# Operands of the routing and norm steps placed in the preparing PSUM bank, in a fused macaron block

**Profile.** How to read it: one execution, slowest core, us unless ns; L and a number is a source line. 1 busy time by engine, 2 the same in 40 slices (tenths; PEclk the granted TensorE clock), 3 DMA queues, 4 the chain that set the end, 5 groups by cost and what they waited for, 6 DMA issues and landing times. The chain is left out here.

```text
span 1968.7 us, 30196 instructions
## 1 busy us (share of the span) xinstructions
PE 1789.5 (91%) x9600; PEld 1088.5 (55%) x9600; DVE 1497.0 (76%) x2379; ACT 1230.1 (62%) x1914; POOL 891.2 (45%) x878
## 2 busy tenths in 40 slices
PE   5999999999987888888888888888799999999999
PEld 3677777777762333333333333333377778777777
DVE  5767776877758888888888888888367876877674
ACT  4556456555545777777777777776556556555654
POOL 4566556555752222222222222221156556656655
PEclk9999999999987999999999999999899999999999
DMA  2000000000020111111111111110000000001000
GB/s 97 22 12 33 22 32 11 32 21 24 19 87 9 52 51 51 52 52 52 51 52 51 51 52 52 46 46 24 28 14 19 22 33 11 32 21 32 11 22 11
DMA packets 42270, 69.59 MB, mean 35 GB/s; under 512 B 8509, under 2 KB 10037, under 8 KB 42165
## 3 DMA queue, kind: packets, MB, share of 16 engines
q1 hardware_dynamic: 37360, 66.20, 10.1%
q0 software_dynamic: 4096, 1.08, 0.3%
q10 hardware_dynamic: 708, 0.98, 0.1%
HBM read 28.36 MB, written 12.58 MB: 21 GB/s over the span
## 5 line engine op out<-in xcount | busy, mean ns | idle before, releaser
L910 POOL TENSOR_TENSOR ffn_hid_low<-ffn_hidden,ffn_hid_high 128x512 fp32r<-128x512 f32 x448 | 580.8, 1298 | 437.8 <-ACT ffn_hid_high L836 436.9
L1465 DVE TENSOR_REDUCE attn_neg_max<-attn_p_score 128x2 f32<-128x1024 f32 x512 | 623.4, 1223 | 120.1 <-PE attn_p_score L1177 118.1
L1317 ACT ACTIVATE attn_exps<-attn_p_score 128x1024 f32<-128x1024 f32 x512 | 520.3, 1024 | 216.1 <-PE attn_p_score L1163 214.2
L836 ACT ACTIVATE ffn_hid_high<-ffn_hidden 128x512 fp32r<-128x512 f32 x448 | 280.9, 627 | 259.5 <-DVE ffn_hidden L977 257.2
L827 ACT ACTIVATE ffn_silu<-ffn_p_gate 128x512 f32<-128x512 f32 x448 | 264.2, 590 | 209.4 <-PE ffn_p_gate L724 209.2
L970 DVE TENSOR_TENSOR ffn_gated<-ffn_silu,ffn_p_up 128x512 f32<-128x512 f32 x352 | 240.8, 684 | 166.0 <-PE ffn_p_up L724 110.6
L1177 PE MATMUL attn_p_score<-k_pack,q_pack 32*128 32x512 f32 x1024 | 259.4, 506 | 52.9 <-ACT attn_exps L1317 37.4
L1194 PE MATMUL attn_p_o<-attn_exps,values 128*32 128x512 f32 x2048 | 276.4, 611 | 7.7 <-ACT attn_o_raw L1323 2.7
L977 DVE TENSOR_TENSOR ffn_hidden<-ffn_gated,ffn_p_spread 128x512 f32<-128x512 f32 x352 | 241.2, 685 | 18.8 <-PE ffn_p_spread L747 8.7
L1163 PE MATMUL attn_p_score<-q_pack,k_pack 32*128 32x512 f32 x1024 | 253.5, 502 | 1.5 <-DVE attn_neg_max L1465 1.5
L1163 PEld LDWEIGHTS attn_p_score<-q_pack,k_pack 32*128 32x128 f32 x1024 | 94.9, 184 | 264.6 <-issue 235.2
(11 more groups left out here) (182 smaller groups left out, 2190.3 us busy)
## 6 DMA issues: line engine op xcount, KB each, us to landing
q_pack<-attn_q_high SPq DMA_DIRECT2D x32, 256.0 KB
k_pack<-attn_k_high SPq DMA_DIRECT2D x32, 256.0 KB
feed_x_in<-in_x SPq DMA_DIRECT2D x16, 256.0 KB, 2.8
ffn_x_res<-in_x SPq DMA_DIRECT2D x16, 256.0 KB, 3.3
after_ffn<-ffn_x_out SPq DMA_DIRECT2D x16, 256.0 KB, 2.0
attn_x_in<-after_ffn SPq DMA_DIRECT2D x16, 256.0 KB, 2.9
k_pack<-attn_k_low SPq DMA_DIRECT2D x16, 256.0 KB
q_pack<-attn_q_low SPq DMA_DIRECT2D x16, 256.0 KB
```

What stands on the lines that cost most here:

```text
L836: nc.scalar.activation(hid_high[s][0:n, :], hidden[s][0:n, :], ACT.Copy).then_inc(high_ready, 1)
L910: nc.gpsimd.tensor_tensor(hid_low[s][0:n, :], hidden[s][0:n, :], hid_high[s][0:n, :].bitcast(F32), ALU.subtract).then_inc(low_ready, 1)
L1317: nc.scalar.activation(exps[n % len(exps)][:], score_bank("exp", b, n)[:], ACT.Exp, scale=inv_sqrt)\
L1465: V.tensor_reduce(neg_max[g % 2][:, j:j + 2, t], score_bank("max", b, n)[:], AX.X, ALU.max, negate=True).then_inc(max_read, 1)
```

**Old kernel.**

- median of three runs: 1974.21 us
- profiled execution, its own time: 1970.61 us
- its span: 1968.7 us
- granted TensorE clock, mean: 0.986
- TensorE busy: 1789.5 us (91%)
- VectorE busy: 1497.0 us (76%), 2379 instructions
- ScalarE busy: 1230.1 us (62%)
- GpSimd busy: 891.2 us (45%)

**Computes.**

```python
def _L0_ffn_ref(hidden_states, gate_w, w_gate, w_up, w_down, sw_gate, sw_up, sw_down):
    ...
    logits = x.astype(jnp.float32) @ gate_w.astype(jnp.float32).T
    scores = jax.nn.softmax(logits, axis=-1)
    topk_w, topk_i = jax.lax.top_k(scores, K)
    topk_w = topk_w / (topk_w.sum(-1, keepdims=True) + 1e-20) * SCALE
    combine = jnp.zeros((T, E), jnp.float32).at[jnp.arange(T)[:, None], topk_i].set(topk_w)
    g = jax.nn.silu(jnp.einsum('td,edf->etf', x, w_gate)) * jnp.einsum('td,edf->etf', x, w_up)
    expert_out = jnp.einsum('etf,efd->etd', g, w_down)
    y = jnp.einsum('te,etd->td', combine, expert_out).astype(x.dtype)
    return y + _swiglu_mlp(identity, sw_gate, sw_up, sw_down)
...
x = x + 0.5 * _L0_ffn_ref(_layernorm(x, axis=-1), ...)
x = x + _L0_attn_ref(_layernorm(x, axis=-1), ...)
x = x + 0.5 * _L0_ffn_ref(_layernorm(x, axis=-1), ...)
```

**Patch.** The first 448 columns of `p_prep` are seven blocks of 64, the first for the logits as before and six for the wide intermediates of routing, and its last 64 columns are eight blocks of 8 for the narrow ones; names that are never alive together share a block. In the feed-forward's loop, `norm_var` and `route` are called with this bank, and the intermediates named in the two tables are written to it and read from it; the others stay in SBUF. The difference of logits and maximum is formed twice, once in the bank and once in SBUF for ScalarE. The first norm part waits until the combine weights of the pair before have been copied out of the bank. The routing outside the loop (set-up, attention) is called without the bank.

```diff
+    WIDE_IN_BANK = {"z": 1, "z2": 2, "is_second": 3, "second": 4, "chosen": 5, "denominator": 6, "inverse": 3,
+                    "combine": 2, "rest": 1}
+    NARROW_IN_BANK = {"first_rank": 0, "second_rank": 1, "total_inv": 2, "sum2": 3, "sum2_inv": 4,
+                      "mean_sum": 5, "m2": 6, "mean": 7, "var_within": 0}
+
+    def wide(self, name, bank):
+
+        if bank is None or name not in self.WIDE_IN_BANK:
+            return self.small[name][:]
+        at = self.WIDE_IN_BANK[name] * 2 * NT * E
+        return bank[:, at:at + 2 * NT * E].rearrange("p (t e) -> p t e", e=E)
+
+    def narrow(self, name, bank):
+
+        if bank is None or name not in self.NARROW_IN_BANK:
+            return (self.one[name] if name in self.one else self.moment[name])[:]
+        at = 7 * 2 * NT * E + self.NARROW_IN_BANK[name] * 2 * NT
+        return bank[:, at:at + 2 * NT]
+
...
-    def norm_var(self, dve, b, part):
-        V, m = self.nc.vector, self.moment
+    def norm_var(self, dve, b, part, kept=None):
+        V, m = self.nc.vector, lambda name: self.narrow(name, kept)
         even_mean, even_m2, odd_mean, odd_m2 = (self.stats[:, :, i] for i in (1, 2, 4, 5))
         if part == 0:
             dve.wait_ge(self.stats_done, b.half(self.STATS_STEPS, 2))
-            V.tensor_tensor(m["mean_sum"][:], even_mean, odd_mean, ALU.add)
-            V.tensor_tensor(m["mean_diff"][:], even_mean, odd_mean, ALU.subtract)
-            V.tensor_tensor(m["m2"][:], even_m2, odd_m2, ALU.add).then_inc(self.stats_done, 1)
+            if kept is not None:
+                need(dve, self.combine_copied, b.half(1))
+            V.tensor_tensor(m("mean_sum"), even_mean, odd_mean, ALU.add)
+            V.tensor_tensor(m("mean_diff"), even_mean, odd_mean, ALU.subtract)
+            V.tensor_tensor(m("m2"), even_m2, odd_m2, ALU.add).then_inc(self.stats_done, 1)
         if part == 1:
             dve.wait_ge(self.stats_done, b.half(self.STATS_STEPS, 3))
             need(dve, self.shift_ready, b.half(1))
-            V.tensor_scalar(m["mean"][:], m["mean_sum"][:], 0.5, None, ALU.mult)
-            V.scalar_tensor_tensor(m["diff2"][:], m["mean_diff"][:], 0.25, m["mean_diff"][:], ALU.mult, ALU.mult)
-            V.tensor_scalar(m["var_within"][:], m["m2"][:], 1.0 / D, EPS, ALU.mult, ALU.add
+            V.tensor_scalar(m("mean"), m("mean_sum"), 0.5, None, ALU.mult)
+            V.scalar_tensor_tensor(m("diff2"), m("mean_diff"), 0.25, m("mean_diff"), ALU.mult, ALU.mult)
+            V.tensor_scalar(m("var_within"), m("m2"), 1.0 / D, EPS, ALU.mult, ALU.add
                             ).then_inc(self.stats_done, 1)
             dve.wait_ge(self.stats_done, b.half(self.STATS_STEPS, 4))
             need(dve, self.rstd_ready, b.half(1))
-            V.tensor_tensor(m["var_eps"][:], m["diff2"][:], m["var_within"][:], ALU.add).then_inc(self.var_ready, 1)
+            V.tensor_tensor(m("var_eps"), m("diff2"), m("var_within"), ALU.add).then_inc(self.var_ready, 1)
         if part == 2:
             dve.wait_ge(self.rstd_ready, b.half(1, 1))
             need(dve, self.normed, b.count(1))
-            V.scalar_tensor_tensor(m["shift"][:], m["mean"][:], -1.0, m["rstd"][:], ALU.mult, ALU.mult
+            V.scalar_tensor_tensor(m("shift"), m("mean"), -1.0, m("rstd"), ALU.mult, ALU.mult
                                    ).then_inc(self.shift_ready, 1)
 
-    def route(self, dve, bank, b, part):
-        V, one = self.nc.vector, self.one
-        per_token = lambda a: a[:].unsqueeze(2).to_broadcast([P, 2 * NT, E])
+    def route(self, dve, bank, b, part, kept=None):
+        V = self.nc.vector
+        wide, narrow = (lambda name: self.wide(name, kept)), (lambda name: self.narrow(name, kept))
+        per_token = lambda a: a.unsqueeze(2).to_broadcast([P, 2 * NT, E])
         logits = bank[:, 0:2 * NT * E].rearrange("p (t e) -> p t e", e=E)
...
-        z, rank = self.small["z"], self.w.rank[:, 0:1, :].to_broadcast([P, 2 * NT, E])
+        z, rank = wide("z"), self.w.rank[:, 0:1, :].to_broadcast([P, 2 * NT, E])
         done = [sum(self.ROUTE_PARTS[:part])]
 
         def step(instruction):
...
         if part == 0:
             dve.wait_ge(self.logits_ready, b.half(1, 1))
             need(dve, self.tanh_ready, b.half(1))
-            step(V.tensor_reduce(one["top"][:], logits, AX.X, ALU.max))
-            V.tensor_tensor(z[:], logits, per_token(one["top"]), ALU.subtract).then_inc(self.z_ready, 1)
+            step(V.tensor_reduce(narrow("top"), logits, AX.X, ALU.max))
+            if kept is not None:
+                V.tensor_tensor(z, logits, per_token(narrow("top")), ALU.subtract)
+            V.tensor_tensor(self.small["z"][:], logits, per_token(narrow("top")), ALU.subtract).then_inc(self.z_ready, 1)
             dve.wait_ge(self.z_ready, b.half(1, 1))
 
-            step(V.scalar_tensor_tensor(self.small["first_ranks"][:], z[:], 0.0, rank, ALU.is_equal, ALU.mult))
+            step(V.scalar_tensor_tensor(wide("first_ranks"), z, 0.0, rank, ALU.is_equal, ALU.mult))
         if part == 1:
-            step(V.tensor_reduce(one["first_rank"][:], self.small["first_ranks"][:], AX.X, ALU.max))
-            step(V.tensor_tensor(self.small["first"][:], rank, per_token(one["first_rank"]), ALU.is_equal))
-            step(V.scalar_tensor_tensor(self.small["z2"][:], self.small["first"][:], -3e38, z[:], ALU.mult, ALU.add))
+            step(V.tensor_reduce(narrow("first_rank"), wide("first_ranks"), AX.X, ALU.max))
+            step(V.tensor_tensor(wide("first"), rank, per_token(narrow("first_rank")), ALU.is_equal))
+            step(V.scalar_tensor_tensor(wide("z2"), wide("first"), -3e38, z, ALU.mult, ALU.add))
         if part == 2:
 
-            step(V.tensor_reduce(one["top2"][:], self.small["z2"][:], AX.X, ALU.max))
-            step(V.tensor_tensor(self.small["is_second"][:], self.small["z2"][:], per_token(one["top2"]), ALU.is_equal))
-            step(V.tensor_tensor(self.small["second_ranks"][:], self.small["is_second"][:], rank, ALU.mult))
+            step(V.tensor_reduce(narrow("top2"), wide("z2"), AX.X, ALU.max))
+            step(V.tensor_tensor(wide("is_second"), wide("z2"), per_token(narrow("top2")), ALU.is_equal))
+            step(V.tensor_tensor(wide("second_ranks"), wide("is_second"), rank, ALU.mult))
         if part == 3:
...
         if part == 6:
-            step(V.tensor_reduce(one["sum2"][:], self.small["picked"][:], AX.X, ALU.add))
-            step(V.tensor_scalar(one["sum2_eps"][:], one["sum2"][:], TOPK_EPS, None, ALU.add))
-            step(V.reciprocal(one["sum2_inv"][:], one["sum2_eps"][:]))
-            step(V.scalar_tensor_tensor(cw[:], self.small["picked"][:], SCALE, per_token(one["sum2_inv"]),
+            step(V.tensor_reduce(narrow("sum2"), wide("picked"), AX.X, ALU.add))
+            step(V.tensor_scalar(narrow("sum2_eps"), narrow("sum2"), TOPK_EPS, None, ALU.add))
+            step(V.reciprocal(narrow("sum2_inv"), narrow("sum2_eps")))
+            step(V.scalar_tensor_tensor(cw, wide("picked"), SCALE, per_token(narrow("sum2_inv")),
                                         ALU.mult, ALU.mult))
         if part == 7:
             need(dve, self.combine_turned, b.half(1))
-            step(V.tensor_copy(parts[0], cw[:]))
-            step(V.tensor_tensor(rest[:], cw[:], parts[0], ALU.subtract))
-            step(V.tensor_copy(parts[1], rest[:]))
-            step(V.tensor_tensor(parts[2], rest[:], parts[1], ALU.subtract))
+            step(V.tensor_copy(parts[0], cw))
+            step(V.tensor_tensor(rest, cw, parts[0], ALU.subtract))
+            step(V.tensor_copy(parts[1], rest))
+            step(V.tensor_tensor(parts[2], rest, parts[1], ALU.subtract))
 
 
 def ffn(nc, name, w, feed, src, dst, front=None):
...
                         if f < 2:
                             feed.norm_stats(dve, b.step(2 + f))
                         if f in (2, 3):
-                            feed.norm_var(dve, b.step(2), f - 2)
+                            feed.norm_var(dve, b.step(2), f - 2, p_prep)
                         if f == 5:
-                            feed.norm_var(dve, b.step(2), 2)
+                            feed.norm_var(dve, b.step(2), 2, p_prep)
                     if followed(b) and b.par == 1:
                         if 2 <= f < 2 + len(feed.ROUTE_PARTS):
-                            feed.route(dve, p_prep, b.step(1), f - 2)
+                            feed.route(dve, p_prep, b.step(1), f - 2, p_prep)
                     front_piece(front_slot(b, f))
 
             def front_piece(at):
```

More of the change, by code:

```diff
@@ L604, in route @@
         if part == 3:
-            step(V.tensor_reduce(one["second_rank"][:], self.small["second_ranks"][:], AX.X, ALU.max))
-            step(V.tensor_tensor(self.small["second"][:], rank, per_token(one["second_rank"]), ALU.is_equal))
-            step(V.tensor_tensor(self.small["chosen"][:], self.small["first"][:], self.small["second"][:], ALU.add))
```

(19 more changed lines are left out.)

**Effect.** The kernel now needs 3.3% less time.

The changed kernel takes 1911.84 us (median of six runs, 1900.91 to 1913.43), the kernel before in the same comparison 1976.07 us (1968.31 to 1978.52). The ratio is 0.967, 95% interval 0.964 to 0.970: 64 us less.

A forecast was written before the change was run, and what follows sets the result against it. TensorE was taken to set the feed-forward pace, with VectorE the limit in routed turns; 14 turns x 3.3 us = 46 us saved, norm and attention adding nothing, gave 1928 us, range 1908 to 1953.

The forecast's parts named there:

- VectorE waits for GpSimd's SBUF access: Routed feed-forward turns: a step with all inputs in SBUF waits for GpSimd, averaging 1214 ns against 225 with PSUM input.
- Some 7 us of waiting goes, one subtraction comes: VectorE in one routed turn: some 7 us of waiting removed, one subtraction of about 0.25 us added.
- 3.3 us per routed turn: Second turn of each pair: 3.3 us gained of some 4.5 us lost, in 14 turns over both feed-forwards.
- 18 us of work against 16.7 us of TensorE: Eight routed tiles after the change: VectorE needs about 18 us, TensorE 16.7, so not all 4.5 us comes back.
- the forecast's 46 us: Whole gain expected over both feed-forwards: 14 routed turns at 3.3 us each.
- The norm steps add nothing: Feed-forward norm steps: they lose waits too, but lie where TensorE does not wait, so no time is gained.
- The way to a slower kernel: Routed turns: bank steps cost 0.3 us more each, or waits persist whatever the other operand; about 1985 us, slower 0.03.

The follow-up runs named there:

- a single wait put back: Changed kernel with the narrow intermediate sum2 back in SBUF, so the step adding epsilon has no PSUM input: 1918.02 us, ratio 0.973 to the kernel before.

**Why the prediction was right in kind and too small in size.**

**Main cause.** In the second turn of each pair VectorE was the limit, because in most parts of routing one step with its inputs in SBUF stood still until a GpSimd subtraction of 1.29 us had ended. With a PSUM input those steps do not wait. In the middle of the first feed-forward a routed turn shrinks from about 37.4 to 32.5 us. There are 14 of them, and together they make up 67 us (4.8 each) of the 70.6 us by which the two feed-forwards became shorter in the profiled executions, 1017.8 to 947.2. The rest is the very first turn of each, 1.8 us shorter; the stretch between them took 1.4 us longer, so that the whole span fell by 69.6 us. With the routing steps alone in the bank the kernel took 1902.9 us against 1969.3; with all steps left in SBUF and only GpSimd's instruction cut from about 1300 to 330 ns it took 1906.0. Two different ways to take the same wait away give the same turn of 32.5 us, and that shows the cause.

**"VectorE waits for GpSimd's SBUF access": right.** `feed_first`, `feed_picked` and `feed_sum_eps` fell from 1210, 1064 and 1150 ns to 221, 221 and 167, still writing SBUF. The Trainium skill says the same in "SBUF — State Buffer", section "Who interferes with whom": a VectorE instruction with two SBUF inputs, or a copy, cast or `tensor_scalar` in a two-port mode, and a GpSimd instruction that reads SBUF exclude each other, and the later one waits for the earlier to end. This case agrees as far as the waits go: the two-input `feed_first` and the one-input `feed_sum_eps` waited alike; the trace does not show in which mode the second one ran. The section also says that a `tensor_reduce` never contends on this chip. The trace agrees: in the kernel before, `feed_total` ran in its usual 0.22 us inside a GpSimd instruction. The two lines are from the timelines of VectorE and GpSimd:

```profile
220.78 0.22 DVE L615 TENSOR_REDUCE feed_total<-feed_exps 128x8 f32<-128x64 f32 x1
...
220.62 1.29 POOL L540 TENSOR_TENSOR feed_xt_low<-feed_xt,feed_xt_high 128x512 fp32r<-128x512 f32 x1
```

The reciprocal, SBUF to SBUF, took 553 to 554 ns in all 16 routings of the kernel before and so never waited either. So the forecast's wording, that a step whose inputs all lie in SBUF waits, was a little too wide. And the change does not give every such step a PSUM input, as the forecast said: `feed_diff`, the three sums of the statistics, `feed_denominator` and some reductions and reciprocals still read SBUF alone. In routing none of those is a step that waited before.

**"Some 7 us of waiting goes, one subtraction comes": right.** The steps of one routing sum to 13.0 us before and 6.5 after, with the added subtraction in it (232 ns). Apart from the reciprocal of 128x64, routing steps that read or write the bank took 167 to 233 ns. The extra length of a step in the bank was 0.01 us or less for most, and 0.03 us for the two that had been the shortest (`feed_denominator` and the first copy of the combine weights, 188 ns before). The reciprocal of 554 ns is 567 in the bank: that was its own length and never a wait.

**"3.3 us per routed turn": the term that was mis-sized, by 1.5 us.** The forecast found about 6 us lost over tiles 3 to 13 of a routed turn. It gave 1.5 us of that to TensorE's small transposes, and held back another 1.2 us, because it expected VectorE to limit the eight routed tiles still, with 18 us of work against 16.7 us of TensorE. Measured, the stretch shrank by 5.0 us, from 29.25 to 24.23, so only 1.2 us is left of the 6.2 (24.2 less 23.0). And VectorE limits nothing that shows: tiles 1 to 13 of a routed turn now take 28.4 us (192.03 to 220.45), as long as in a turn without routing (222.71 to 251.14), and TensorE shows no idle time from 192 to 252 us. Two things were left out of the comparison of 18 with 16.7. Those eight tiles now take 17.7 us (tile 2 at 194.12 to tile 10 at 211.79 in the silu's timeline), not 16.7; 0.4 us of the difference is the tile that also holds the four transposes of the previous turn's output (2.53 us between silus instead of 2.09). And the down product of a tile follows three tiles behind, so that TensorE has other work while VectorE is late: VectorE stays nearly without a gap from 201.6 to 215.4 without holding it up. How much the lag of three tiles gives was not tested by itself. 14 x 1.5 = 21 us is what lies between the forecast's 46 us and the 67 us that the routed turns gave.

**"The norm steps add nothing": right within what timing shows, not quite in the trace.** With the norm steps alone in the bank the kernel took 1971.1 us against 1969.3, ratio 1.002 (1.000 to 1.004). The norm lies in the turn without routing, which takes 30.7 us before and after, wherever the norm steps read. The exception is the very first turn of each feed-forward: with the norm steps alone moved those two were 2.5 and 1.2 us shorter, and both feed-forwards together 5.1 us (one profiled execution of each kernel). Moreover the move only handed the wait on: `feed_diff` reads one SBUF tile twice and went from 155 ns to 732 (mean, first feed-forward), because it had formerly slipped through behind the wait of `feed_mean`. The changed kernel's timelines of VectorE and GpSimd show it:

```profile
228.25 0.17 DVE L582 TENSOR_SCALAR ffn_p_prep<-ffn_p_prep 128x8 f32<-128x8 f32 x1
228.33 1.08 DVE L583 SCALAR_TENSOR_TENSOR feed_diff<-feed_mean_diff 128x8 f32<-128x8 f32 x1
229.32 0.16 DVE L584 TENSOR_SCALAR ffn_p_prep<-ffn_p_prep 128x8 f32<-128x8 f32 x1
...
228.08 1.30 POOL L934 TENSOR_TENSOR ffn_hid_low<-ffn_hidden,ffn_hid_high 128x512 fp32r<-128x512 f32 x1 [0.40 <-ACT ffn_hid_high L860]
```

**The way to a slower kernel** (steps in the bank 0.3 us longer each, or a wait whatever the other operand) did not happen: no routing step in the bank is longer than 233 ns but the reciprocal of 128x64 (567 ns, 553 before), and none waits for GpSimd.

**What to carry to other kernels.**

Where a small VectorE step takes as long as a GpSimd instruction that runs beside it, compare it with a step of its shape that has a PSUM input: a large gap is a wait, and moving one input to a PSUM bank that is idle then takes it away at almost no cost. Within a chain of dependent steps only the first eligible one pays, so a chain must be moved as a whole: a remaining step inherits the wait, as `feed_diff` did here. And price it by the stage: 5 us per turn where VectorE was the limit, nothing in the turns where TensorE was.

**What was not expected of the hardware.**

The runs of one kernel differ by 10 us together with TensorE's mean granted clock: the changed kernel took 1900.9 and 1902.2 us at 0.985 and 0.984, and 1911.8 to 1913.4 us at 0.976 to 0.978. Only one execution of each kernel has a trace, so where the clock was lower is seen only between kernels: near the two ends of attention. These are stages of 40 us of the changed kernel, and then of the one with a single wait put back (clock third from the end):

```profile
560.00:600.00 40.00, 32.93 (x186) 11.70 (x186) 34.76 (x42) 21.95 (x27) 8.77 (x16) 0.81 0.01 2
600.00:640.00 40.00, 35.41 (x245) 13.51 (x241) 34.04 (x44) 30.57 (x38) 13.86 (x21) 1.00 0.20 64
```

```profile
560.00:600.00 40.00, 33.59 (x136) 10.71 (x137) 28.22 (x37) 16.68 (x20) 9.24 (x16) 0.52 0.01 3
600.00:640.00 40.00, 35.30 (x243) 13.15 (x241) 33.79 (x44) 30.46 (x39) 9.12 (x16) 1.00 0.15 50
```

In the first 40 us of the stretch the clock is near the 1.2 GHz level for most of the time in the second kernel (0.52) and for less of it in the first (0.81), and TensorE gets through 136 records instead of 186; 40 us later both are at 2.4 GHz. From the last turn of the first feed-forward to the first of the second the profiled executions need 885.0 us (changed) and 895.9 us (one wait put back), though nothing in attention differs. What decides it stays open, and with four to six runs of each kernel it is not shown that the change of the program moved it. With routing alone in the bank, all four runs had 0.983 to 0.989, which is the likely reason why that kernel's median (1902.9 us) lies below that of the full change (1911.8 us, four of six runs at 0.976 to 0.978): in the feed-forwards themselves it is 2.3 us slower, not faster.
